# A metaformer layer with routed experts on one core: the guard of the shared tiles in pieces, their second-layer products a slot later, three blank writes moved

**Profiler page.** How to read it: one execution, slowest core, us unless ns; L and a number is a source line. 1 busy time by engine, 2 the same in 40 slices (tenths; PEclk the granted TensorE clock), 3 DMA queues, 4 the chain that set the end, 5 groups by cost and what they waited for, 6 DMA issues and landing times.

```text
span 949.5 us, 16345 instructions
## 1 busy us (share of the span) xinstructions
PE 811.8 (85%) x5707; PEld 601.7 (63%) x5707; DVE 725.4 (76%) x1735; ACT 600.8 (63%) x997; POOL 265.0 (28%) x297
## 2 busy tenths in 40 slices
PE   5665749999999996999999999999999888888375
PEld 4554629888999985455555555555556788777364
DVE  5997847997899981787888888888657777777453
ACT  5887936642544550778787877777766666666233
POOL 3445036640565563011111122121112211122100
PEclk9886969999999998999999999999999999999776
DMA  6459984600332214572634445362515666664299
GB/s 191 136 172 216 219 211 154 223 7 1 102 126 70 71 57 113 172 219 62 216 104 151 132 135 142 126 202 88 178 37 166 209 240 227 221 232 146 64 382 352
DMA packets 67521, 148.87 MB, mean 157 GB/s; under 512 B 10278, under 2 KB 40090, under 8 KB 61424
## 3 DMA queue, kind: packets, MB, share of 16 engines
q1 hardware_dynamic: 47920, 98.34, 32.2%
q0 software_dynamic: 13648, 39.20, 14.9%
q10 hardware_dynamic: 5872, 10.29, 2.9%
HBM read 82.33 MB, written 69.60 MB: 160 GB/s over the span
## 4 chain that ended last, share of the span: by engine, by line
PE 59%; DVE 14%; DMA 7%; issue 5%; ACT 4%; POOL 1%; SPq 0%; ACTq 0%; POOLq 0%; DVEq 0%
PE banks L1548 18%; PE banks L1526 17%; PE banks L1458 6%; DMA out_dram<-planar 3%; PE banks L1397 3%; PE banks L1450 3%; PE banks L1332 2%; PE banks L1563 2%; PE banks L1324 2%; DVE hi L971 2%; DMA w_raw<-in_w 2%; DVE h_hl L1236 1%; DVE y_rows L1272 1%; DVE y_fix L1268 1%; PE banks L1389 1%
## 5 line engine op out<-in xcount | busy, mean ns | idle before, releaser
L1526 PE MATMUL banks<-x_hl,w_hl 128*128 128x480 f16 (+1 forms) x1488 | 255.1, 308 | 18.6 <-DVE h_hl L1236 18.6
L1548 PE MATMUL banks<-h_hl,w_hl 128*128 128x480 f16 (+1 forms) x1488 | 255.3, 308 | 11.3 <-DVE y L1253 9.6
L612 POOL DMA_INDIRECT token_y<-y_rows,number x94 | 97.7, 1039 | 430.7 <-DVE y_rows L1272 415.9
L1548 PEld LDWEIGHTS banks<-h_hl,w_hl 128*128 128x128 f16 x1488 | 135.2, 98 | 95.0 <-DVE h_hl L1236 14.2
L1526 PEld LDWEIGHTS banks<-x_hl,w_hl 128*128 128x128 f16 x1488 | 135.9, 98 | 91.7 <-issue 21.5
L1236 DVE TENSOR_TENSOR h_hl<-h,h_hl 128x480 f16<-128x480 f32 (+1 forms) x188 | 104.9, 558 | 83.4 <-ACT h L765 81.1
L763 ACT ACTIVATE h_hl<-banks,unit_all 128x480 f16<-128x480 f32 x128 | 96.1, 751 | 73.2 <-PE banks L1526 71.5
L763 ACT ACTIVATE h_hl<-banks,unit_free 128x192 f16<-128x192 f32 x120 | 61.1, 510 | 54.8 <-DVE h_hl L1236 31.7
L765 ACT ACTIVATE h<-banks,unit_all 128x480 f32<-128x480 f32 x128 | 95.2, 744 | 0.0
L600 POOL DMA_INDIRECT slot_rows<-ut,slot x56 | 60.6, 1083 | 71.1 <-DVE slot L1094 57.7
L1458 PE MATMUL banks<-wv,fc 128*128 128x256 f32 x288 | 73.0, 385 | 0.0
(11 more groups left out here) (187 smaller groups left out, 1547.3 us busy)
## 6 DMA issues: line engine op xcount, KB each, us to landing
w_hl<-w_kept SPq DMA_DIRECT2D x30, 1024.0 KB, 5.2
w_raw<-in_w SPq DMA_DIRECT2D x16, 1024.0 KB, 6.8
w_kept<-w_hl SPq DMA_DIRECT2D x16, 1024.0 KB, 9.3
slot_rows<-ut POOLq DMA_DIRECT2D x8, 1590.0 KB, 28.6
work<-in_x SPq DMA_DIRECT2D x18, 512.0 KB, 3.9
token_y<-ut POOLq DMA_DIRECT2D x6, 1536.0 KB, 7.2
y_in<-token_y SPq DMA_DIRECT2D x18, 512.0 KB, 11.7
out_dram<-planar ACTq DMA_DIRECT2D x18, 512.0 KB, 6.5
```

The lines of the kernel that those rows point to most:

```text
L612: pool.indirect_dma_start(out=token_y[:, :], out_offset=bass.IndirectOffsetOnAxis(number[s % KEEP][0:tile_p, j:j + 1], 0), in_=y_rows[s % ...
L1526: last = pe.matmul(o, w1_hl[b][:, wp, u, f * P:(f + 1) * P], x_hl[s % 2][:, xp, u, 0:width(s)], start=n == 0, stop=n == 5)
L1548: last = pe.matmul(banks[:, 3 + u, 0:width(s)], w2_hl[b][:, wp, f, u * P:(u + 1) * P], part[:, hp, 0:width(s)], start=f == 0 and wp + hp = ...
```

**Old kernel.**

| what | value |
|---|---|
| time, median | 944.98 us |
| the profiled execution | 951.26 us, span 949.5 us |
| busy: TensorE matmul / VectorE / ScalarE / GpSimd | 811.8 / 725.4 / 600.8 / 265.0 us |
| 760 to 800 us (shared tiles): TensorE / VectorE / ScalarE busy | 33.32 / 30.27 / 26.32 us of 40, granted clock 1.00 |
| 120 to 160 us (query stage begins): TensorE / VectorE / ScalarE / GpSimd busy | 27.63 / 21.66 / 19.81 / 19.51 us of 40, granted clock 0.74 |
| blank writes of slot_rows | 8 of 1590.0 KB, median 28.6 us from issue to landing, and one of 265.0 KB, 51.5 us |
| blank writes of token_y | 6 of 1536.0 KB, median 7.2 us |
| basis loads of the query stage | 18 of 96.0 KB, median 3.3 us |

**Computes.**

```python
# x: (1, 256, 96, 96) float32, 9216 tokens of 256 channels
# 1. x = x + value conv of the normalised x, times (1 + mask); a Fourier filter feeds a query conv
mask = (mask_KQ @ Fuse_Q_mask).reshape(B, C, H, W)
x = x + fuse_Value + fuse_Value * mask
# 2. mixture of experts on the normalised tokens, 8 experts of width 1024, one chosen per token
idx = jnp.argmax(probs, axis=-1)                       # expert of each token
buf = zeros.at[idx, pos_safe].set(x, mode='drop')      # rows of one expert together, at most 1440
hmid = jax.nn.relu(jnp.einsum('ecd,edf->ecf', buf, w1) + b1[:, None, :])
ybuf = jnp.einsum('ecf,efd->ecd', hmid, w2) + b2[:, None, :]
y = ybuf[idx, pos_g] * (prb * kept)[:, None]
y = jnp.nan_to_num(y, nan=0.0, posinf=10000.0, neginf=-10000.0)   # the guard
x = x + y                                              # and back to planes
```

**Modification.** In the shared tiles' steps the guard's five operations go after slots 6 (two), 7 (one) and, in the next step, 0 (two); the first such step splits its second guard over slots 1, 2 and 4. The y of the step before is scaled by ScalarE one slot later. No down product stands in slot 3, and two stand in slot 4. VectorE forms the whole hidden block itself only in slots 1 and 2, where it did so in slots 1, 3, 5 and 7; ScalarE does it in the other six. Three blank writes of slot_rows (two of 1590.0 KB, one of 265.0 KB) go from the end of GpSimd's first stage to chunks 2, 4 and 6 of the query stage. Four small tables are made after that stage and not at the start, with a semaphore of their own.

```diff
@@ -51,6 +51,7 @@
 OWN = EXPERT_STEPS * STEP
 OWN_TILES = -(-(CAP - OWN) // REST)
 CAND = E * OWN_TILES
+SHARED = (1, 2)
 FREE = (HW - E * (OWN + 1)) // REST + E
 STEPS = FIXED + FREE
 UNIT_REC = 18
@@ -573,10 +567,8 @@
                     blank_slots(k - (NCH - 3))
 
             unrolled(NCH, 2, [(1, x_offset), (1, x_part), (1, blank_rows)])
-            for q in range(3, SLOTS // P // BLANK):
+            for q in range(3, SLOTS // P // BLANK - 2):
                 blank_slots(q)
-            pool.dma_start(slot_rows[SLOTS:ROWS, :].rearrange("(p r) c -> p r c", p=P),
-                           blank[:, :, :].broadcast_to([P, (ROWS - SLOTS) // P, ROW])).then_inc(blanks, 16)
 
             def power(k, m, over):
                 hold(pool, squared, k * 2 + 2, held)
@@ -590,7 +582,22 @@
                     pool.dma_start(token_y.rearrange("(p r) c -> p r c", p=P)[:, q * BLANK:(q + 1) * BLANK, :],
                                    blank[:, :, 0:C].broadcast_to([P, BLANK, C])).then_inc(blanks, 16)
 
-            unrolled(NCH, 2, [(0, power), (0, blank_tokens)])
+            def last_blanks(k, m, over):
+                if k in (2, 4):
+                    blank_slots(SLOTS // P // BLANK - 2 + k // 4)
+                if k == 6:
+                    pool.dma_start(slot_rows[SLOTS:ROWS, :].rearrange("(p r) c -> p r c", p=P),
+                                   blank[:, :, :].broadcast_to([P, (ROWS - SLOTS) // P, ROW])).then_inc(blanks, 16)
+
+            unrolled(NCH, 2, [(0, power), (0, blank_tokens), (0, last_blanks)])
+            pool.iota(limit[:, :, :], pattern=[[0, E], [REST, OWN_TILES]], base=OWN, channel_multiplier=0,
+                      allow_small_or_imprecise_dtypes=True).then_inc(tables_made, 1)
+            pool.iota(first_row[:, :].rearrange("p (e n) -> p e n", e=E), pattern=[[STRIDE, E], [REST, OWN_TILES]],
+                      base=OWN - SLOTS, channel_multiplier=0, allow_small_or_imprecise_dtypes=True).then_inc(tables_made, 1)
+            pool.iota(of_expert[:, :].rearrange("p (e n) -> p e n", e=E), pattern=[[1, E], [0, OWN_TILES]],
+                      base=0, channel_multiplier=0, allow_small_or_imprecise_dtypes=True).then_inc(tables_made, 1)
+            pool.iota(turn_no[:, :], pattern=[[1, FREE]], base=1, channel_multiplier=0,
+                      allow_small_or_imprecise_dtypes=True).then_inc(tables_made, 1)
 
             pool.wait_ge(blanks, 16 * BLANKS)
 
@@ -761,7 +768,7 @@
                 bias, unit = rec[:, 8 + f:9 + f], rec[:, SH:SH + 1]
                 part = banks[:, g % 3, 0:width(s)]
                 last = act.activation(h_hl[f % 4][:, 0, 0:width(s)], part, ACT.Relu, bias=bias, scale=unit)
-                if s < FIXED or f % 2 == 0:
+                if s < FIXED or f not in SHARED:
                     last = act.activation(h32[f % 2][:, 0:width(s)], part, ACT.Relu, bias=bias, scale=unit)
                 last.then_inc(h_ready, 1)
 
@@ -806,7 +813,8 @@
                                 round_w(e, e % 2, n)
                     if f == 3 and s < STEPS - 1:
                         x_rounded(s + 1)
-                    if s and f in (4, 6) and (f - 4) // 2 < rounds(s - 1):
+                    late = s >= FIXED
+                    if s and f in (4 + late, 6 + late) and (f - 4) // 2 < rounds(s - 1):
                         scale_y(s - 1, (f - 4) // 2)
             keep_y0(STEPS - 1)
             scale_y(STEPS - 1, 0)
@@ -1240,7 +1249,7 @@
                         dve.wait_ge(units_loaded, 16 * FREE)
                     dve.tensor_scalar(whole, banks[:, g % 3, 0:width(s)], rec[:, SH:SH + 1], rec[:, 8 + f:9 + f],
                                       ALU.mult, ALU.add).then_inc(h_whole, 1)
-                    dve.wait_ge(h_whole, (s - FIXED) * (KF // 2) + f // 2 + 1)
+                    dve.wait_ge(h_whole, (s - FIXED) * len(SHARED) + SHARED.index(f) + 1)
                     dve.scalar_tensor_tensor(lo_part, whole, 0.0, hi_part, ALU.max, ALU.subtract).then_inc(h_lo, 1)
 
             def keep_y1(s):
@@ -1253,23 +1262,28 @@
                 dve.tensor_scalar(y32[:, 1, 0:width(s)], banks[:, 4, 0:width(s)], rec[:, SY:SY + 1], rec[:, 17:18],
                                   ALU.mult, ALU.add).then_inc(y1_kept, 1)
 
-            def guard_y(s, r):
+            def guard_y(s, r, steps=(0, 1, 2, 3, 4)):
 
                 tile_p = tiles(s)[1]
                 bad, fix = y_bad[0:tile_p, :], y_fix[0:tile_p, :]
                 y = y_rows[s % 2][0:tile_p, 2 * r:2 * r + 2, :].rearrange("p j c -> p (j c)")
                 base = 5 * (rounds_to(s) + r)
-                dve.wait_ge(y_scaled, rounds_to(s) + r + 1)
-                if base:
-                    dve.wait_ge(y_guard, base)
-                dve.tensor_scalar(bad, y, 0.0, 0.0, ALU.mult, ALU.not_equal).then_inc(y_guard, 1)
-                dve.tensor_scalar(fix, y, FMAX, None, ALU.is_gt).then_inc(y_guard, 1)
-                dve.wait_ge(y_guard, base + 2)
-                dve.scalar_tensor_tensor(fix, y, -FMAX, fix, ALU.is_lt, ALU.subtract).then_inc(y_guard, 1)
-                dve.wait_ge(y_guard, base + 3)
-                dve.tensor_scalar(fix, fix, -1e4, None, ALU.mult).then_inc(y_guard, 1)
-                dve.wait_ge(y_guard, base + 4)
-                dve.copy_predicated(y, bad, fix).then_inc(y_guard, 1)
+                if 0 in steps:
+                    dve.wait_ge(y_scaled, rounds_to(s) + r + 1)
+                    if base:
+                        dve.wait_ge(y_guard, base)
+                    dve.tensor_scalar(bad, y, 0.0, 0.0, ALU.mult, ALU.not_equal).then_inc(y_guard, 1)
+                if 1 in steps:
+                    dve.tensor_scalar(fix, y, FMAX, None, ALU.is_gt).then_inc(y_guard, 1)
+                if 2 in steps:
+                    dve.wait_ge(y_guard, base + 2)
+                    dve.scalar_tensor_tensor(fix, y, -FMAX, fix, ALU.is_lt, ALU.subtract).then_inc(y_guard, 1)
+                if 3 in steps:
+                    dve.wait_ge(y_guard, base + 3)
+                    dve.tensor_scalar(fix, fix, -1e4, None, ALU.mult).then_inc(y_guard, 1)
+                if 4 in steps:
+                    dve.wait_ge(y_guard, base + 4)
+                    dve.copy_predicated(y, bad, fix).then_inc(y_guard, 1)
 
             rank_tiles()
             for n in range(W_PARTS, 2 * W_PARTS):
@@ -1292,15 +1306,22 @@
                         for n in range(2 * W_PARTS):
                             if LO_SLOTS[n] == (s % EXPERT_STEPS, f):
                                 rest_w(e, e % 2, n)
-                    if f == 5 and s:
+                    if s > FIXED and f == 0:
+                        guard_y(s - 2, 0, (3, 4))
+                    if s == FIXED + 1 and f in (1, 2, 4):
+                        guard_y(s - 2, 1, {1: (0, 1), 2: (2,), 4: (3, 4)}[f])
+                    if s >= FIXED and f in (6, 7):
+                        guard_y(s - 1, 0, (0, 1) if f == 6 else (2,))
+                    if f == 5 and 0 < s < FIXED:
                         guard_y(s - 1, 0)
                     if f == 3 and s < STEPS - 1:
                         x_rest(s + 1)
-                    if f == 7 and s and rounds(s - 1) == 2:
+                    if f == 7 and 0 < s < FIXED:
                         guard_y(s - 1, 1)
                     if f == 7 and s == 0:
                         choose()
             keep_y1(STEPS - 1)
+            guard_y(STEPS - 2, 0, (3, 4))
             guard_y(STEPS - 1, 0)
 
             def add_y(k, m, over):
@@ -1572,8 +1593,10 @@
                 e = s // EXPERT_STEPS + 1
                 for f in range(KF):
                     up(s, f)
-                    if s or f >= 3:
-                        down(*divmod(s * KF + f - 3, KF))
+                    if (s or f >= 3) and not (s >= FIXED and f == 3):
+                        down(*divmod(s * KF + f - 3, KF) if not (s >= FIXED and f == 4) else (s, 0))
+                    if s >= FIXED and f == 4:
+                        down(s, 1)
                     if e < E and (s % EXPERT_STEPS, f) in BOUND_SLOTS:
                         pe.wait_ge(xe_lo, s + (2 if f > 2 else 1))
                         bound(e, BOUND_SLOTS.index((s % EXPERT_STEPS, f)))
```

More of the change, by code:

```diff
@@ L316, in program @@
         totalled = sem("totalled")
+        tables_made = sem("tables_made")
         plan_steps = sem("plan_steps")
@@ L377, in program @@
         u_rows = [ut[:, CT * b:CT * b + CT, :] for b in range(3)] + [ut_last[:, :, :]]
-        MADE, CONSTS, TABLES, CONST_V, ROUTED, PLACED = 15, 2, 4, 7, 8, 6
+        MADE, CONSTS, TABLES, CONST_V, ROUTED, PLACED = 11, 2, 4, 7, 8, 6
         BLANKS = (SLOTS // P + NT) // BLANK + 1
@@ L522, in _ @@
             pool.iota(tok_no[:, :], pattern=[[P, NT]], base=0, channel_multiplier=1).then_inc(made, 1)
[L523 to L531, removed]
+            pool.wait_ge(made, 6)
             for m in (ident, ident16):
@@ L1188, in rank_tiles @@
                 dve.wait_ge(totalled, 1)
+                dve.wait_ge(tables_made, 4)
```

**Predicted.** In the shared tiles' steps TensorE should set the pace but is stopped by VectorE. From 944.98 us, 15 us came off for the shared tiles and 4 for the query stage: 926 us, range 918 to 934.

**Effect.** Faster: a run takes 0.6% less time than it did.

The changed kernel takes 939.72 us (median of five, 938.58 to 940.98); the kernel before, timed beside it, 945.31 us. The ratio is 0.994, with an interval of 0.9926 to 0.9955: 5.6 us less, not 19. The profiled execution took 939.72 us, span 937.9 us.

What follows compares the result with a forecast made beforehand.

Steps and rivals of the forecast that it cites:

- 15 from the shared tiles: Shared tiles' steps: about 9.8 us a step instead of 10.82, 1.0 us saved, times 15 steps: 15 us.
- 4 from the moved blank writes: Query stage: of the third wave product's 6.06 us basis-load wait and VectorE's following 4.70 us, some 4 us should go.
- both waits: TensorE, shared tiles, about twelve steps: 16.6 us for remainders behind the guard, 6.7 us for y's second half; should mostly go.
- The new stop of 0.9 us a step: Shared steps: last two guard pieces in slot 0 precede remainders of slots 1 and 2; TensorE reaches slot 4 sooner.
- then compete with later basis loads, but VectorE's own work sets that pace: Query stage: about 3.4 MB of moved blank writes share DMA with later basis loads, without setting VectorE's pace.
- The four tables: Tables made later by GpSimd, claimed to be off the path; no time counted.
- The strongest way to slower: Query stage: moved blanks starve successive basis loads, two or three 6 us waits; bunched remainders cancel the guard's gain; about 952 us.

**Why the prediction was wrong: the moved writes held GpSimd.**

The forecast was 926 us, 19 us less: 15 from the shared tiles and 4 from the moved blank writes. The time came to 939.72 us, 5.6 us less.

**The main cause.** The shared tiles saved what they were to save; the blank writes, moved into the query stage, gave much of it back, since GpSimd issues them in order between the additions on which that stage waits, and the token_y write behind chunk 5 (counted from 0) then held it for 10.1 us. Apart from each other, on a later occasion where the kernel before took 952.94 us, the changed shared steps alone took 13.3 us off (939.64 us), and the moved writes alone added 3.3 us (956.26 us), with a stop of 12.47 us. With the whole change but the three writes issued after the last token write, the stop was gone and the kernel took 931.06 us, 21.9 us less than before; with them issued from ScalarE's queue in the same stretch the stop was 0.69 us and the kernel took 935.58 us. The whole change, timed once more on another occasion beside 953.36 us, took 942.71 us, with a stop of 12.33 us.

**The shared tiles: right in size, half right in mechanism.** The step was forecast to fall from 10.82 to about 9.8 us and fell to 9.92; 15 steps were to give 15 us, and the traces show 14.4. TensorE's wait for the remainders (VectorE's low parts) behind the guard fell from 16.6 us in twelve steps to 4.8 us in eleven and a half. But "both waits should mostly go" failed for the second: the first down product, a slot later, still waits 0.51 us for the second half of y, where it waited 0.56. The new stop of 0.9 us a step that the forecast put wholly at slot 4's up product is this wait of 0.5 us and one of 0.4 us at the up product; that the two add up to 0.9 us is luck.

**The query stage: the step that failed.** The forecast took 4 us off for the moved writes and put the price of moving them at nothing; alone, they added 3.3 us. It treated them as traffic: they "then compete with later basis loads, but VectorE's own work sets that pace". TensorE's wait of 6.06 us for the third chunk's basis load did go, and as traffic the writes were the smaller part: issued from ScalarE's queue in the same stretch, they ended the query stage 2.2 us later than issued late, and the whole kernel took 4.5 us longer; issued by GpSimd there, it took 11.65 us longer than late, though on another occasion. What was left out is the engine that issues them. GpSimd's 1.24 us for an issue fits into its idle time; a held issue does not, because the next chunk's power, root and cast stand behind it. The Trainium skill ("DMA: Bandwidth & Descriptors", section "Issuing engines are not separate DMA queues") says that DMAs of all issuing engines interleave on the same 16 DMA engines and that spreading the issue only saves the issuing sequencer's time, which it calls usually small beside the DMA itself. The traces agree with the sharing: between 135 and 160 us basis loads landed in a median of 7.8 us beside ScalarE's writes and 2.8 us with late ones. The issuing engine's time was not small here: the stop of 10.1 us is nearly as long as the 11.4 to 14.0 us in which the three writes before it landed. The four tables, made by GpSimd from 212.0 to 212.7 us, stayed off the chain that ended last, as forecast.

**The base of the sum.** The forecast took 4 us of a wait off a median of 944.98 us, but the wait stood in an execution of 951.26 us, 6.3 us above that median; that gap was in view beforehand. On the later occasions the kernel before took 953 us, with this wait at 7.92 us and the blank writes at 203 GB/s, and the changed kernel gained 10.65 us; in the first timing, with the changed kernel's blank writes at 242 GB/s, the kernel before took 945.3 us and the gain was 5.6 us. It is likely that at the higher rate the kernel before hardly had this wait, so that the move had little to take away and the stop counted nearly in full: 14.4 - 5.6 = 8.8 us lost. No trace of the kernel before at that rate was taken, so this part is argued and not shown. The later occasions were on two chips, and both gave 953 us; the chip of the first timing is not on record, so whether the level belongs to a chip or to a time is open.

**The strongest way to slower** was a row of starved basis loads with two or three waits of 6 us; no chain of such waits came. TensorE's basis waits in the changed kernel come to 2.8 us in all, 1.6 us the longest.

**What stays open** is why the issue is held. When it is let go shows in the traces: in the changed kernel the write before it was issued at 146.76 us and landed 14.0 us later, and the held write starts 0.5 us after that. With the moved writes alone, with the whole change once more and with ScalarE's queue the held write starts 0.4 us after the one before it has landed, after stops of 12.47, 12.33 and 0.69 us. In each of these the held write is the eleventh of GpSimd's program. In the kernel before and with late writes the tenth had already landed, and the eleventh goes through. It is not the number of writes under way alone, since the kernel before issues six in a row in 6.15 us and three more around them without a stop, with most of them unlanded. So among the blank writes a stop was seen only at the eleventh, and only while earlier ones were under way. What sets that place, their number or their bytes, is not shown; no run varied it.

**What to carry to other kernels.**

A DMA that is moved into another stage takes its issuing engine with it: ask what else that engine does there in order, and who waits for it, before asking about bytes. Moving the writes past the stage's other writes of the same queue, or to another engine's queue, made the same move worth 8.6 us and 4.1 us beyond the shared steps alone (939.64 us against 931.06 and 935.58). And before a wait is taken off a median, the profiled execution's own time is compared with that median: a gap as large as the wait says that the wait may not be in the runs that are timed.

**What was not expected of the hardware.**

The same blank writes, with the DMA engines full, ran at 242 GB/s in one trace, 220 in another and 202 to 203 in the later ones, and the median of the unchanged kernel moved from 945.3 to 953.4 us between the occasions. VectorE's subtraction that forms the low part took 3.29 us beside a GpSimd addition of 2.69 us, where it mostly takes 1.23 us. Its cast took 0.69 us where no GpSimd addition ran when it began, and 1.21 to 2.46 us where one did; in the first six such chunks of the changed kernel the cast ended 0.55 or 0.56 us after the addition, wherever in the addition it had begun. The rows show the two together; no run parted them.
